# Expert outputs: from a stored copy and weighted gathers to indirect accumulating DMAs on the residual, with the last layer's weights rounded on POOL

## What was changed

The residual after the first attention is written to a DRAM array `summed`, with one spare tile of rows behind it. The product that turns one-hot rows into a tile's row numbers also yields, in two fp16 parts formed on POOL, each slot's weight. VectorE multiplies a tile's result by that weight, and POOL adds the tile to `summed` by an indirect accumulating DMA; holes go to the spare rows. Each such DMA waits for the one before. Behind the loop `summed` is read back into `xs` in six pieces. The last layer's weights are loaded into the space of `xs` during the loop; VectorE takes their maxima there from tile 3 on, and POOL scales and rounds them beside tiles 14 to 27. The clamp is gone. VectorE's loop is unrolled for its first 20 tiles.

```diff
-            def rows_out(k):
-                sp.wait_ge(m_yc, k.t + 1)
-                sp.dma_start(rows_back[bass.ts(k.t, P), :], y_out[:, k.p, :]).then_inc(m_back[k.p], 16)
+            for t in range(T + 1):
+                sp.wait_ge(a_fin, min(t + 1, T))
+                sp.dma_start(summed[t * P:(t + 1) * P, :], xs[:, t % T, :]).then_inc(summed_from, 16)
+            sp.wait_ge(summed_from, 16 * (T + 1))
+            sp.wait_ge(b_xn, T)
...
+            sp.wait_ge(m_back, 16 * NT)
+            for n, (a, b) in enumerate(BACK):
+                sp.dma_start(xs[:, a:b, :],
+                             summed[a * P:b * P, :].rearrange("(t p) d -> p t d", p=P)).then_inc(back_in[n], 16)
...
+            for g in range(T * TOPK // group):
+                some = slice(g * group, (g + 1) * group)
+                pool.wait_ge(r_tile, g + 1)
+                for n, part in enumerate((p_high, p_low)):
+                    of_slot = part.rearrange("p t j -> p (t j)")[:, some].unsqueeze(2)
+                    last = nc.gpsimd.tensor_tensor(slot_hot[:, some, 1 + n, :], tile_hot[:, some, :],
+                                                   of_slot.to_broadcast([P, group, NT]), ALU.mult)
+                last.then_inc(r_whot, 1)
...
-            for t in range(T):
-                if t >= YB:
-                    pool.wait_ge(g_two, t - YB + 1)
-                for j in range(TOPK):
-                    pool.indirect_dma_start(
-                        out=y_in[:, t % YB, j, :], in_=rows_back[:, :], out_offset=None,
-                        in_offset=bass.IndirectOffsetOnAxis(ap=slot_i[:, t, j:j + 1], axis=0)
-                    ).then_inc(g_in[t % YB], 16)
+            def scatter(n):
+                pool.wait_ge(m_yc, n + 1)
+                if n > 0:
+                    pool.wait_ge(m_back, 16 * n)
+                pool.indirect_dma_start(
+                    out=summed[:, :], in_=y_out[:, n % 2, :], in_offset=None,
+                    out_offset=bass.IndirectOffsetOnAxis(ap=dest_i[:, n:n + 1], axis=0),
+                    compute_op=ALU.add).then_inc(m_back, 16)
+
+            def scale_piece(n, some):
+                pool.wait_ge(l1_scales, n + 1)
+                for src, _, r, c in pieces[n][some]:
+                    last = nc.gpsimd.tensor_scalar(src, src, wrc[0:r, c:c + 1], MAGIC, ALU.mult, ALU.add)
+                last.then_inc(l1_scaled, 1)
+
+            def whole_piece(n, some, scaled, done):
+                pool.wait_ge(l1_scaled, scaled)
+                for src, dst, _, _ in pieces[n][some]:
+                    last = nc.gpsimd.tensor_scalar(dst, src, -MAGIC, None, ALU.add)
+                if done:
+                    last.then_inc(l1q_ready, 1)
...
+            LAG = 5
+            for n in range(NT):
+                gather(n)
...
+                if n >= LAG:
+                    scatter(n - LAG)
+                if n == 14:
+                    scale_piece(0, fore)
...
+                elif n == 27:
+                    whole_piece(2, both, 5, True)
+            for n in range(NT - LAG, NT):
+                scatter(n)
...
-                last = mm(bank(5)[:, 0:NT], place_hot[:, n, :], tile_hot[:, n, :],
+                last = mm(bank(5)[:, 0:3 * NT], place_hot[:, n, :],
+                          slot_hot[:, n, :, :].rearrange("p a n -> p (a n)"),
...
             def back(k):
                 dve.wait_ge(m_y, k.t + 1)
-                at_least(dve, m_back[k.p], k.half * 16)
-                ts(y_out[:, k.p, :], bank(6 + k.p)[:, 0:D], 1.0 / WS, None, ALU.mult).then_inc(m_yc, 1)
+                at_least(dve, m_back, (k.t - 1) * 16)
+                ts(y_out[:, k.p, :], bank(6 + k.p)[:, 0:D], slot_w[:, cols1(k.t)], None,
+                   ALU.mult).then_inc(m_yc, 1)
...
-            steps(dve, NT, [(2, fetch_up), (1, hidden), (1, fetch_down), (1, low), (0, back)])
+            steps(dve, NT, [(2, fetch_up), (1, hidden), (1, fetch_down), (1, low), (0, back),
+                            (0, weights_beside)], peel=BESIDE)
...
-                stt(xs[:, t, :], y_in[:, p, 0, :], rs[:, 6, t:t + 1], xs[:, t, :], ALU.mult,
-                    ALU.add).then_inc(g_one, 1)
-                dve.wait_ge(g_one, t + 1)
-                stt(xs[:, t, :], y_in[:, p, 1, :], rs[:, 7, t:t + 1], xs[:, t, :], ALU.mult,
-                    ALU.add).then_inc(g_two, 1)
-                dve.wait_ge(g_two, t + 1)
-                nc.vector.bn_stats(stat[:, t, :], xs[:, t, :]).then_inc(st2, 1)
+            for n, (a, b) in enumerate(BACK):
+                dve.wait_ge(back_in[n], 16)
+                for t in range(a, b):
+                    nc.vector.bn_stats(stat[:, t, :], xs[:, t, :]).then_inc(st2, 1)
```

More of the change, by code:

```diff
@@ L66, in block_program @@
     TOPK = 2
-    YB = 8
     NT = TOPK * T * S // P + E - 1
@@ L81, in block_program @@
     WS = 64.0
+    PSC = 2.0 ** 15
     SCALE0 = float(D) ** -0.5
@@ L117, in __call__ @@
                                    **dict(zip(names, shape)))
-        xs = sb("xs", [P, T, D])
+        region_s = sb("region_s", [P, T * D])
+        xs = region_s[:, :].rearrange("p (t d) -> p t d", d=D)
         stat = sb("stat", [P, T, 6])
@@ L151, in block_program @@
         xg_in = sb("xg_in", [P, 2, 2 * D], f16)
-        slot_i = sb("slot_i", [P, T, TOPK], i32)
         tile_e = sb("tile_e", [P, NT], i32)
         source_i = sb("source_i", [P, NT], i32)
+        dest_i = sb("dest_i", [P, NT], i32)
+        slot_w = sb("slot_w", [P, NT])
+        dummy = sb("spare_row", [P, 1])
+        hole = sb("hole", [P, NT])
         take = Carve(region_r)
@@ L185, in block_program @@
         at_place_h = take([T * TOPK], f16)
+        slot_hot = take([T * TOPK, 3, NT], f16)
+        p_scaled = take([T, TOPK])
+        p_high, p_low = take([T, TOPK], f16), take([T, TOPK], f16)
         take = Carve(region_r)
@@ L195, in block_program @@
         w12_now = [[take([DC, H2], f16) for _ in range(2)] for _ in range(2)]
-        take = Carve(region_r)
-        y_in = take([YB, TOPK, D])
         take = Carve(region_w)
@@ L209, in block_program @@
         rc1 = sb("rc1", [P, NH])
[L211 to L214, removed]
+        take = Carve(region_s)
+        wraw = take([2, IC, D])
+        wdraw = [take([I]), sb("wdraw1", [P, I])[:, :]]
+        wqb = sb("wqb", [P, 2, IC, D], bf16)
+        wdqb = sb("wdqb", [P, DC, I], bf16)
+        diag = sb("diag", [P, DC, P])
         take = Carve(region_w)
@@ L243, in block_program @@
         rows_kept = nc.dram_tensor("rows_kept", [T * P, 2 * D], f16).ap()
-        rows_back = nc.dram_tensor("rows_back", [NT * P, D], f32).ap()
+        summed = nc.dram_tensor("summed", [(T + 1) * P, D], f32).ap()
         ps = st.enter_context(nc.psum_tensor("ps", [P, 8, 512], f32))
@@ L265, in block_program @@
         sig_exp = sem("sig_exp")
-        l1_scales, l1_scaled, l1_clamped = sem("l1_scales"), sem("l1_scaled"), sem("l1_clamped")
+        l1_scales, l1_scaled = sem("l1_scales"), sem("l1_scaled")
+        l1_max = sem("l1_max")
         l1q_ready = sem("l1q_ready")
@@ L281, in block_program @@
             sem(n) for n in ("r_d", "r_e", "r_one", "r_rank", "r_slot", "r_hot", "r_at", "r_source")]
+        r_p, r_split, r_tile, r_whot, r_dest = [
+            sem(n) for n in ("r_p", "r_split", "r_tile", "r_whot", "r_dest")]
         w_in = [sem("w_in0"), sem("w_in1")]
@@ L285, in block_program @@
         m_in = [sem("m_in0"), sem("m_in1")]
-        m_back = [sem("m_back0"), sem("m_back1")]
+        summed_from = sem("summed_from")
+        m_back = sem("m_back")
+        back_in = [sem(f"back_in{n}") for n in range(6)]
         m_w12, m_w3, m_tr, m_trc, m_u, m_s, m_h, m_hh, m_hl, m_y, m_yc = [
             sem(n) for n in ("m_w12", "m_w3", "m_tr", "m_trc", "m_u", "m_s", "m_h", "m_hh", "m_hl", "m_y", "m_yc")]
-        g_in = [sem(f"g_in{n}") for n in range(YB)]
         c_kin = [sem("c_kin0"), sem("c_kin1")]
-        g_one, g_two = sem("g_one"), sem("g_two")
         st_done = sem("st_done")
@@ L317, in block_program @@
                    for c in range(IC)] for w in range(2)]
-        pieces.append([(wdraw[:, c, :], wdqb[:, c, :], P, 2 * IC + c) for c in range(DC)])
+        pieces.append([(wdraw[c], wdqb[:, c, :], P, 2 * IC + c) for c in range(DC)])
+        BACK = [(0, 1), (1, 2), (2, 4), (4, 8), (8, 12), (12, T)]
         block = st.enter_context(nc.Block())
@@ L343, in _ @@
             steps(sp, T, [(0, keep)])
-            def rows_out(k):
-                sp.wait_ge(m_yc, k.t + 1)
-                sp.dma_start(rows_back[bass.ts(k.t, P), :], y_out[:, k.p, :]).then_inc(m_back[k.p], 16)
-            steps(sp, NT, [(0, rows_out)])
-            sp.wait_ge(m_w3, NT)
+            for t in range(T + 1):
[3 more added lines that the diff above has]
+            sp.wait_ge(b_xn, T)
             full = I // P
@@ L357, in _ @@
                 sp.dma_start(wraw[0:I - full * P, n, full, :], src[full * P:I, :]).then_inc(l1w_in[n], 16)
```

(145 more changed lines are left out.)

## The computation

```python
x = x + _L0_xattn_ref(_layernorm(x), ctx, ctx, w_q, w_k, w_v, 1)
x = x + _L0_ffn_ref(_layernorm(x), w12, w3, gate_w)     # the change
x = x + _L1_xattn_ref(ctx, _layernorm(x), ctx, Wk, Wq, Wv)
x = x + _L1_ffn_ref(_layernorm(x), clip_x, clip_down, w_gate, w_up, w_down)

def _L0_ffn_ref(x, w12, w3, gate_w):
    topk_scores, topk_idx = top_k(einsum('btd,ed->bte', x, gate_w), 2)
    topk_probs = softmax(topk_scores)
    total_probs = sum(one_hot(topk_idx, E) * topk_probs[..., None], axis=-2)
    h12 = einsum('btd,ehd->bteh', x, w12)
    hidden = silu(h12[..., :H]) * h12[..., H:]
    expert_out = einsum('bteh,edh->bted', hidden, w3)
    return sum(total_probs[..., None] * expert_out, axis=-2)

def _weight_fake_quant(w):                              # last block
    scale = max(abs(w), axis=1, keepdims=True) / 127
    return clip(round(w / scale), -128, 127) * scale
```

## Where the time went without the edit

| what | value |
|---|---|
| median of three runs | 611.22 us |
| span of the profiled execution | 609.9 us |
| busy: TensorE (PE) / VectorE (DVE) | 425.6 us (70%) / 491.9 us (81%) |
| busy: ScalarE (ACT) / POOL | 326.4 us (54%) / 182.6 us (30%) |
| gathers of rows into tiles, line 428, x39 | 952 ns each on POOL |
| gathers of results, line 438, x32 | 962 ns each on POOL |
| a 128x256 multiply on POOL, line 460 | 627 ns |
| a maximum over 128x512 on VectorE, line 1283 | 680 ns |

### Profiler output for the unedited kernel

The page is one execution under the profiler, slowest core; times in us unless marked ns, Lnnn a source line. Parts: engine busy times, 40 slices in busy tenths (PEclk is TensorE's granted clock), DMA queues, the critical chain, the costliest instruction groups (busy, mean ns, idle before and its releaser), DMA issues.

```text
span 609.9 us, 14317 instructions
## 1 busy us (share of the span) xinstructions
PE 425.6 (70%) x4774; PEld 358.3 (59%) x4774; DVE 491.9 (81%) x1078; ACT 326.4 (54%) x793; POOL 182.6 (30%) x279
## 2 busy tenths in 40 slices
PE   2688784913999999999980213888887786087283
PEld 1577673902999999999970112666766664032141
DVE  2588887686688888888876965899999997989882
ACT  2376775500344344343433623999998997455650
POOL 5011110002122122221206783456665561000043
PEclk9999996555999999999996555999999998589676
DMA  8165560300121221212218330000000000000022
GB/s 254 70 211 213 190 210 31 112 10 26 45 62 60 61 68 60 60 60 69 58 38 254 104 86 17 10 20 18 9 17 17 17 0 1 0 2 0 1 70 69
DMA packets 26522, 40.85 MB, mean 67 GB/s; under 512 B 3840, under 2 KB 21408, under 8 KB 26496
## 3 DMA queue, kind: packets, MB, share of 16 engines
q1 hardware_dynamic: 21552, 29.04, 14.2%
q0 software_dynamic: 4176, 11.41, 6.3%
q10 hardware_dynamic: 768, 0.09, 0.1%
HBM read 31.22 MB, written 9.31 MB: 66 GB/s over the span
## 4 chain that ended last, share of the span: by engine, by line
PE 43%; DVE 30%; issue 10%; ACT 7%; DMA 4%; POOL 2%; DVEq 1%; SPq 1%; ACTq 0%; POOLq 0%
PE ps L607 17%; PE ps L618 8%; DVE region_w L1297 4%; DVE nm L1283 3%; DVE region_w L1290 3%; PE ps L681 2%; DMA xs<-in_x 2%; ACT region_w L829 2%; PE ps L571 2%; PE ps L771 2%; DVE region_w L1389 2%; DVE region_r L1028 2%; ACT region_w L927 2%; POOL region_r L438 2%; PE ps L524 2%
## 5 line engine op out<-in xcount | busy, mean ns | idle before, releaser
L607 PE MATMUL ps<-region_r,region_x 128*128 128x128 f16 x1872 | 112.5, 221 | 1.6 <-ACT region_r L853 1.6
L607 PEld LDWEIGHTS ps<-region_r,region_x 128*128 128x128 f16 x1872 | 109.2, 99 | 2.9 <-ACT region_r L853 2.1
L428 POOL DMA_INDIRECT xg_in<-rows_kept,source_i x39 | 37.1, 952 | 180.2 <-PE ps L596 119.9
L927 ACT ACTIVATE region_w<-ps,nm 128x128 f32<-128x128 f32 x256 | 74.4, 391 | 10.4 <-DVE nm L1283 10.0
L857 ACT ACTIVATE region_r<-ps 128x512 f32<-128x512 f32 x39 | 23.3, 597 | 89.5 <-PE ps L607 89.5
L618 PE MATMUL ps<-region_r 128*128 128x256 f16 x468 | 57.5, 272 | 1.6 <-DVE region_r L1203 1.6
L681 PE MATMUL ps<-region_w 128*128 128x256 f16 x384 | 54.1, 278 | 3.6 <-DVE region_w L1297 3.3
L1290 DVE TENSOR_TENSOR region_w<-ps,region_w 128x512 f16<-128x512 f32 x64 | 43.9, 687 | 5.0 <-ACT region_w L936 4.4
L618 PEld LDWEIGHTS ps<-region_r 128*128 128x128 f16 x468 | 44.2, 98 | 6.3 <-DVE region_r L1220 1.9
L1283 DVE TENSOR_REDUCE nm<-ps 128x4 f32<-128x512 f32 x64 | 43.5, 680 | 3.5 <-PE ps L681 3.5
L691 PE MATMUL ps<-ident,region_w 128*128 128x128 f32 x256 | 39.4, 276 | 6.0 <-ACT region_w L927 5.9
(11 more groups left out here) (218 smaller groups left out, 975.8 us busy)
## 6 DMA issues: line engine op xcount, KB each, us to landing
region_x<-in_experts SPq DMA_DIRECT2D x16, 768.0 KB, 4.4
rows_back<-region_r SPq DMA_DIRECT2D x39, 128.0 KB, 1.7
xs<-in_x SPq DMA_DIRECT2D x4, 512.0 KB, 9.9
region_r<-in_ctxT POOLq DMA_DIRECT2D x16, 128.0 KB, 3.3
rows_kept<-region_x SPq DMA_DIRECT2D x16, 128.0 KB, 1.7
region_w<-in_ctxT SPq DMA_DIRECT2D x16, 128.0 KB, 2.1
out_x<-region_r SPq DMA_DIRECT2D x16, 128.0 KB, 1.7
region_w<-in_w_down SPq DMA_DIRECT2D x1, 704.0 KB, 8.1
```

The source lines that it names most:

```text
L428: pool.indirect_dma_start(out=xg_in[:, n % 2, :], in_=rows_kept[:, :], out_offset=None, in_offset=bass.IndirectOffsetOnAxis(ap=source_i[:, ...
L607: last = mm(bank(1 + 2 * k.p + n // HC)[:, n % HC * P:(n % HC + 1) * P], w[:, c, n * P:(n + 1) * P], xgT[:, k.p, (a + c) * P:(a + c + 1) * P],
L927: last = act.activation(pr1[:, s % 2, j * P:(j + 1) * P], bank(4 + s)[:, j * P:(j + 1) * P], ACT.Exp, bias=nm1[:, s, j:j + 1])
```

## A guess before measuring

The prediction took TensorE to set the expert loop's pace at 4.2 us a tile. From 611 us it took 31 us behind the loop and added 6 us (5 loop burdens, 1 routing product): 586 us, range 578 to 603.

## Timing with the edit

The kernel now needs 1.1% more time.

The changed kernel takes 618.5 us (617.4 to 619.1, four runs) against 611.3 us before: ratio 1.0113, 95% interval 1.0091 to 1.0134. It is slower by 7 us (1.1%); the forecast was 25 us less than before. The profiled execution spans 617.0 us (609.9 before).

The account below looks back on a forecast made before the run.

Parts of the forecast that it names:

- 0.94 + 2.8 = 3.7 us against 4.2 us, which just fits.: Expert loop: a scatter-add's issue (0.94 us) plus landing (2.8 us, as a gather) fits within TensorE's 4.2 us a tile.
- strongest way to the other side: Expert loop: scatter-adds landing after 5 us make 6 us a tile, 68 us more, about 648 us; chance of slower 0.09.
- I put 5 us on that: Expert loop: 5 us for slower accumulating writes, 14 maxima on VectorE and 28 rounding steps on POOL.
- 1 us on the wider routing product: Routing product, widened by the change: 1 us added to the kernel's time.
- The 31 us behind the loop: Loop end to next attention: gathers, late rounding and weighted sums go; first transpose at about 340.5 instead of 371.57 us.
- 9.4 in the sum: Behind the loop: reading back 2.1 MB takes 7.4 us at 284 GB/s, with about 2 us until landed.
- the 6.1 us of the kernel before: Behind the loop: first statistics row to first transpose of the next attention, taken as 6.1 us, unchanged.
- the 23 us of the forecast: Stretch behind the loop after the change, with 31 us removed and the next attention's first transpose at about 340.5 us.

## Looking back

### Why the prediction was wrong

**The main cause.** The accumulating DMAs form a chain that is slower than a tile, because each must have landed before POOL issues the next, and POOL's rounding work stands between its DMAs. The loop grew by 28.8 us (158.8 to 187.6 us between the first and the last down projection, TensorE's last product of a tile), which is more than the 25.7 us gained behind it. With the rounding on ScalarE the loop took 174.2 us; with that and two copies of the residual, so that an accumulating DMA waits only for the one before the last, it took 162.0 us, and the kernel 585.3 us instead of 618.5 (the second copy was not added in, so half of the expert sum is missing from that result). So of the loop's 28.8 us about 13 are the rounding, 12 the chain, and 3 remain. With two copies and the rounding left on POOL the loop took 175.2 us, which gives the same shares in the other order. The chain also cost 8 us behind the loop, where its last DMAs were still queued. Four result buffers with one copy changed nothing (618.3 us), so it was the wait for the landing and not a lack of buffers.

**"0.94 + 2.8 = 3.7 us against 4.2 us, which just fits."** This is the step that failed. The link was sized by a gather. A gather's 2.8 us to landing already include its issue, so the sum counted that twice, and it left out the time from a landing to the next issue; the two slips nearly cancel. What failed is the landing: an accumulating DMA of the same 128 rows of 1 KB took 1.67 us to issue and 3.9 us to land, and POOL needed another 0.75 us from landing to the next issue (not in the prediction). That makes 4.65 us a tile, above the 4.2 us at which TensorE had run. Written without accumulation, the same rows landed in 2.4 us, and the chain fitted. The prediction did name the mechanism as its strongest way to the other side, with the gain gone from 5 us a tile on. That the mean came to 4.94 us a tile is partly luck for that rival: the link alone is 4.65 us, and the rest came from the rounding, which it did not hold. With the rounding off POOL, the chain alone left the kernel at 606.8 us, 0.9% below the kernel before and above the predicted range; it took both to make it slower. The rival was given too small a chance, for want of a row for an accumulating DMA. The Trainium skill, "DMA: Bandwidth & Descriptors", section "Anatomy of one DMA — SWDGE (gpsimd) path", puts a DMA from POOL at about 2.0 us plus its bytes at 436 GB/s, an estimate of 2.3 us for these 128 KB; the plain write's 2.4 us agree, the accumulating one's 3.9 us do not. The same page's "Rules for kernel authors" says that one accumulating DMA must have landed before another touches the same bytes; leaving the wait out on a single copy was not tried here.

**"I put 5 us on that": the loop's other burdens.** The 28 rounding steps on POOL were lumped in with VectorE's maxima and mis-sized. A 128x256 rounding step took 1.1 to 1.5 us at the median on POOL and 0.40 us on ScalarE (the step that ends in bf16). Two or three of them between an accumulating DMA and the next gather make a slot of 5 to 8 us against TensorE's 4.2, and the gathered tiles come late behind them. This does not hang on the chain: with two copies of the residual, the rounding on POOL still cost 13.2 us of the loop (175.2 against 162.0 us), and POOL waited for other engines for only 2.4 of 95 us there. With the rounding moved to ScalarE and nothing else changed, the kernel took 606.8 us. VectorE's maxima, feared in the same breath, stayed in the loop in the fastest variant at 4.26 us a tile. Its trace puts the 3 us that remain at four tiles right behind maxima and scales on VectorE, where TensorE waits for VectorE's weight copies (2.4 us in three waits); no run left the maxima out. So the rounding was the dear part of this term, and the maxima cost at most about 3 us.

**"1 us on the wider routing product."** It came to 5.5 us up to the first down projection, 4.7 us of it up to the first transposes. VectorE's products of a group of one-hot rows with row numbers took 1.56 us beside POOL's new products, 0.55 us with POOL idle, and there are four groups. The Trainium skill, "SBUF — State Buffer", section "Who interferes with whom", says that a VectorE instruction with two SBUF inputs contends with a POOL instruction that reads SBUF; the trace agrees with the slowing. That contention was not priced at all. With POOL held back until those products were done, its own products slowed VectorE's next step (1.22 to 1.51 us) and nothing was won.

**The 31 us behind the loop.** The mechanism held: gathers, weighted sums and the late rounding left the path, and the read-back took what was summed for it (9.1 us from the last landing to the last piece, 9.4 in the sum). The size was off by 5 us, the net of two errors. The sum had one accumulating DMA left at the end of the loop, landed less than 6 us after the last down projection began; in fact the chain lagged, and the last one was issued 11 us after and landed after 14.8 us. Against that the steps from the first statistics row to the first transpose took 3.1 us, where the sum took over the 6.1 us of the kernel before. The first of these 16-column steps took 0.58 us before and 0.19 us after. Before, POOL was busy for 9.95 of the 10.6 us around them, after it was idle; that this is the reason was not tested. In the runs whose chain was no longer too slow (two copies, or plain writes) the stretch was 20 us instead of 28.4, even less than the 23 us of the forecast.

### What to carry to other kernels

Before a store is replaced by a chain of accumulating DMAs, size one link as issue-to-landing of an accumulating DMA plus the time until the issuing engine goes on, and hold it against the pace of the loop; a gather's time is no measure for it. If the link does not fit, alternate between two destinations, so that the wait is for the one before the last. The two must then be added up, which no run here paid for. An estimate from the kernel before is 7 us for the second read (2.1 MB at 284 GB/s) and up to 9 us for 16 additions (0.55 us each); on top of 585.3 us that would still be below 611. Work put on the engine that issues the loop's DMAs is not free because that engine is mostly idle: it stands between the DMAs in program order, and an engine that is off that path (here ScalarE) can take it.

### What the runs showed of the hardware that was not expected

- An indirect DMA of 128 rows of 1 KB from SBUF to DRAM: 0.99 us to issue and 2.4 us to landing as a plain write, 1.67 and 3.9 us as an accumulating one; accumulation lengthens the issue on POOL, not only the transfer.
- From the landing on which POOL waits to its next indirect DMA 0.77 us pass (190.99 to 191.76 us with four buffers).
- Elementwise steps on POOL and VectorE slow each other: two 156-column products on VectorE took 0.55 us with POOL idle and 1.56 us beside it, and two 312-column products on POOL took 2.52 us beside VectorE and 1.37 us as the last pair, with VectorE idle.
